# Second layer of a graph network: half 0 of three more blocks by float16 parts

**Trace summary.** How to read it: one execution, slowest core, us unless ns; L and a number is a source line. 1 busy time by engine, 2 the same in 40 slices (tenths; PEclk the granted TensorE clock), 3 DMA queues, 4 the chain that set the end, 5 groups by cost and what they waited for, 6 DMA issues and landing times.

```text
span 234.3 us, 5082 instructions; the slowest of 8 cores (233.1 to 234.3 us)
## 1 busy us (share of the span) xinstructions
PE 215.7 (92%) x1391; PEld 135.4 (58%) x1391; DVE 185.8 (79%) x416; ACT 181.3 (77%) x314; POOL 60.7 (26%) x77
## 2 busy tenths in 40 slices
PE   6899899999989798999999899999999999999930
PEld 5666566666656333444444487775454767888720
DVE  1599899999999799999998495569785865756782
ACT  2699899999986799999998355278977778677451
POOL 3576676777630100000000069000000000000241
PEclk9999999999999999999999999999999999999995
DMA  5974654579100000000000000000000000000013
GB/s 106 281 199 83 222 161 132 137 135 335 79 3 3 0 0 0 1 1 3 0 0 0 0 1 3 0 3 0 0 6 0 0 3 0 1 4 0 0 46 137
DMA packets 6795, 12.21 MB, mean 52 GB/s; under 512 B 880, under 2 KB 2032, under 8 KB 6640
## 3 DMA queue, kind: packets, MB, share of 16 engines
q1 hardware_dynamic: 6624, 11.82, 18.4%
q10 hardware_dynamic: 144, 0.07, 0.1%
HBM read 10.83 MB, written 1.05 MB: 51 GB/s over the span
## 4 chain that ended last, share of the span: by engine, by line
PE 60%; DVE 13%; issue 10%; ACT 9%; DMA 2%; POOL 2%; DVEq 1%; SPq 0%; ACTq 0%; POOLq 0%
PE ps L690 9%; PE ps L837 9%; PE ps L812 4%; PE ps L803 4%; PE ps L804 4%; PE ps L665 3%; ACT store L920 3%; PE ps L663 3%; PE ps L662 3%; DMA x_ring<-x_nbd 2%; PE ps L699 2%; PE ps L698 2%; PE ps L703 2%; DVE chan_st L1151 2%; PE ps L741 2%
## 5 line engine op out<-in xcount | busy, mean ns | idle before, releaser
L1001 ACT ACTIVATE store<-ps,gate_bias 128x256 f32<-128x256 f32 (+2 forms) x78 | 40.4, 562 | 7.6 <-PE ps L837 3.7
L1151 DVE BATCH_NORM_STATS2 chan_st<-store 128x6 f32<-128x512 f32 x63 | 40.3, 677 | 0.0
L920 ACT ACTIVATE store<-ps 128x512 f32<-128x512 f32 x64 | 36.6, 601 | 3.5 <-DVE chan_st L1151 1.6
L948 ACT ACTIVATE store<-store,bn_shift,bn_scale 128x1024 f32<-128x1024 f32 (+1 forms) x33 | 36.7, 1187 | 1.4 <-DVE bn_shift L1131 1.4
L609 POOL TENSOR_TENSOR half_ring<-x_ring,half_ring 128x512 f16<-128x512 f32 x28 | 32.5, 1168 | 14.3 <-ACT half_ring L925 14.3
L690 PE MATMUL ps<-store,w_rows 128*128 128x512 f32 x64 | 30.6, 599 | 2.2 <-ACT store L948 1.4
L587 POOL TENSOR_TENSOR ln_rstd<-ln_var,minus_half 128x4 f32<-128x4 f32 x8 | 8.2, 1022 | 82.3 <-DVE ln_minus_mean L1252 82.2
L837 PE MATMUL ps<-store,lstm_rows 128*128 128x256 f32 (+2 forms) x96 | 28.3, 438 | 0.0
L665 PE MATMUL ps<-agg,w 128*128 128x512 f16 x64 | 24.2, 379 | 0.7 <-DVE agg L1071 0.6
L804 PE MATMUL ps<-store,lstm 128*128 128x256 f16 (+5 forms) x102 | 24.9, 282 | 0.0
L803 PE MATMUL ps<-store,lstm 128*128 128x256 f16 (+5 forms) x102 | 24.6, 283 | 0.0
(11 more groups left out here) (142 smaller groups left out, 405.7 us busy)
## 6 DMA issues: line engine op xcount, KB each, us to landing
x_ring<-x_nbd SPq DMA_DIRECT2D x28, 256.0 KB, 4.5
rows<-x_nbd SPq DMA_DIRECT2D x4, 256.0 KB, 7.9
lstm_rows<-wih_t SPq DMA_DIRECT2D x1, 1024.0 KB, 9.5
lstm_rows<-whh_t SPq DMA_DIRECT2D x1, 768.0 KB, 10.9
out<-rows SPq DMA_DIRECT2D x3, 256.0 KB, 2.6
w_rows<-w_t SPq DMA_DIRECT2D x2, 128.0 KB, 4.8
out<-rows SPq DMA_DIRECT2D x2, 128.0 KB, 2.6
wg_sb<-wg SPq DMA_DIRECT2D x2, 64.0 KB, 3.7
```

Source lines behind the costliest of these rows:

```text
L920: nc.scalar.activation(store[:, h, c * BANK:(c + 1) * BANK], ps[:, CH_BANKS[c % CH_RING][h], :], ACT.Copy).then_inc(chan_stored, 1)
L948: nc.scalar.activation(hidden, hidden, ACT.Relu, bias=bn_shift[:, h:h + 1], scale=bn_scale[:, h:h + 1])\
L1001: nc.scalar.activation(unit_act(n, gate), ps[:, u.banks[j], 0:u.cols], ACT.Tanh if gate == G else ACT.Sigmoid, bias=gate_bias[:, row:row + ...
L1151: nc.vector.bn_stats(chan_st[:, h, c, :], stored)\
```

**Old kernel.**

| what | before |
|---|---|
| time, median of 3 runs | 237.34 us (237.28 to 237.50) |
| the profiled execution | 236.13 us, span 234.3 us on its slowest core |
| TensorE matmul busy | 215.7 us, 92% |
| VectorE busy | 185.8 us, 79% |
| ScalarE busy | 181.3 us, 77% |
| GpSimd busy | 60.7 us, 26% |
| granted TensorE clock, mean | 0.983 to 0.991 on the eight cores |

**Task.**

```python
agg = einsum('nm,bmd->bnd', A_hat, features)       # 128 batches x 128 nodes x 128 channels
x   = agg.reshape(-1, d)
h   = relu(batchnorm(x @ W1.T + b1, g1, be1))      # 256 hidden channels, two halves of 128
out = h @ W2.T + b2                                # the second layer: 256 -> 128 channels
out = batchnorm(out, g2, be2)                      # needs the mean and variance of all rows
x   = layernorm(x0 + out)                          # then a recurrent layer and another layernorm
```

**Change tried.** Blocks 5, 9 and 13 take half 0 by float16 parts too: one more cast on ScalarE, one more subtraction on VectorE, and six float16 matmuls in place of two float32 ones on TensorE, per block. The six slots are handed out in TensorE's order of use to both kinds of user, so that the waits on a slot are worked out from that list. The subtraction stands in VectorE's order behind the statistics of block k - 2 and ahead of the parts of block k + 1, for block k + 2.

```diff
+FIRST_BY_PARTS = (5, 9, 13)
+SLOT_USERS = [user for k in range(len(BLOCKS)) for user in ([(0, k + 1)] if k + 1 in FIRST_BY_PARTS else []) + [(1, k)]]
...
-        def relu16(k, part, chunks):
-
-            slot = relu_slots[k % R_RING]
+        def relu16(k, part, chunks, h=1):
+
+            slot = relu_slots[SLOT_USERS.index((h, k)) % R_RING]
...
+        def wait_slot(eng, h, k):
+
+            number = SLOT_USERS.index((h, k))
+            if number >= R_RING:
+                half, block = SLOT_USERS[number - R_RING]
+                eng.wait_ge(out_summed, chunks_through(block if half == 1 else block - 1))
...
             def first_half(k):
 
+                if k in FIRST_BY_PARTS:
+                    return first_half_by_parts(k)
...
+            def first_half_by_parts(k):
+
+                pe.wait_ge(first_hi_done, FIRST_BY_PARTS.index(k) + 1)
+                for c in chunks_of(k):
+                    wait(pe, out_stats, c - OUT_RING + 1)
+                    acc, hi = ps[:, OUT_BANKS[c % OUT_RING], :], relu16(k, 0, [c], 0)
+                    nc.tensor.matmul(acc, w2_16[:, 0, 0, :], hi, start=True, stop=False)
+                    nc.tensor.matmul(acc, w2_16[:, 1, 0, :], hi, start=False, stop=False)
+                pe.wait_ge(first_lo_done, FIRST_BY_PARTS.index(k) + 1)
+                for c in chunks_of(k):
+                    nc.tensor.matmul(ps[:, OUT_BANKS[c % OUT_RING], :], w2_16[:, 0, 0, :], relu16(k, 1, [c], 0),
+                                     start=False, stop=False)
...
+                if h == 0 and k in FIRST_BY_PARTS:
+                    wait_relu(act, 0, k)
+                    wait_slot(act, 0, k)
+                    nc.scalar.activation(relu16(k, 0, chunks_of(k), 0), hidden, ACT.Copy).then_inc(first_hi_done, 1)
...
+            def first_lo(k):
+
+                if k not in FIRST_BY_PARTS:
+                    return
+                chunks = chunks_of(k)
+                dve.wait_ge(first_hi_done, FIRST_BY_PARTS.index(k) + 1)
+                nc.vector.tensor_tensor(relu16(k, 1, chunks, 0), hidden_columns(0, chunks), relu16(k, 0, chunks, 0),
+                                        ALU.subtract).then_inc(first_lo_done, 1)
...
+                first_lo(k + 2)
                 relu_hi(k + 1)
                 relu_lo(k + 1)
```

More of the change, by code:

```diff
@@ L402, in build_program @@
         relu_lo_done = sem("relu_lo_done")
+        first_hi_done, first_lo_done = sem("first_hi_done"), sem("first_lo_done")
         out_summed, out_stats = sem("out_summed"), sem("out_stats")
@@ L949, in _ @@
                     .then_inc(relu_done[h], 1)
+                if h == 0 and k in FIRST_BY_PARTS:
+                    wait_relu(act, 0, k)
+                    wait_slot(act, 0, k)
+                    nc.scalar.activation(relu16(k, 0, chunks_of(k), 0), hidden, ACT.Copy).then_inc(first_hi_done, 1)
                 if h == 1 and hi_by(k) == "act":
                     wait_relu(act, 1, k)
-                    if k >= R_RING:
-                        act.wait_ge(out_summed, chunks_through(k - R_RING))
+                    wait_slot(act, 1, k)
                     nc.scalar.activation(relu16(k, 0, chunks_of(k)), hidden, ACT.Copy).then_inc(relu_hi_done["act"], 1)
@@ L1168, in relu_hi @@
                 wait_relu(dve, 1, k)
-                if k >= R_RING:
-                    dve.wait_ge(out_summed, chunks_through(k - R_RING))
+                wait_slot(dve, 1, k)
                 nc.vector.tensor_copy(relu16(k, 0, chunks_of(k)), hidden_columns(1, chunks_of(k)))\
```

**Estimate beforehand.** The prediction took VectorE's last statistics to bound the second layer: 3.4 us of subtractions, partly filling gaps, end them about 1.3 us late, while TensorE's 1.3 us saving turns into waits for banks. Predicted 238.6 us, range 237.6 to 239.5.

**After the run.** The kernel now needs 1.4% more time.

| what | before | after |
|---|---|---|
| median time | 237.31 us (236.50 to 237.50, 4 runs) | 240.14 us (239.58 to 240.67, 4 runs) |
| ratio of the times, 95% interval | | 1.0139 (1.0107 to 1.0171) |
| span of the profiled execution, slowest core | 234.3 us | 238.9 us |
| second-layer stage, each of the eight cores | 52.54 to 52.55 us | 55.47 to 55.56 us |

The change made the kernel slower by 1.4%, 3.3 us by the ratio and 2.8 us between the medians. The stage of the last line is the time from the start of VectorE's second `bn_shift` (the first batch norm is ready) to the start of its third (the second batch norm is ready), from its timeline on each core. It is 2.93 us longer, and on all cores alike to 0.1 us, while the start of the stage differs from core to core by 1.3 us in the profile before and 2.8 us in the one after.

The account below looks back on a forecast made before the run.

Parts of the forecast that it names:

- TensorE paces the chain, and by parts a block saves it 0.43 us, 1.3 us in all: Second layer: TensorE sets the pace at 3.01 us a block; half 0 falls from 1.72 to about 1.30 us in three blocks.
- VectorE's three subtractions cost 3.4 us, partly fill gaps, and the end comes about 1.3 us later: Second layer, VectorE: each added subtraction holds it 1.14 us; the last statistics, which the batch norm awaits, end about 1.3 us late.
- ScalarE's three casts hardly delay the end, since it is idle for 4.65 us before its next work: Second layer, ScalarE: three added casts of about 1.06 us each fit its 4.65 us of idle time and hardly delay the end.
- VectorE's gaps of 2.5 us are room for the subtractions, at best all of it: VectorE from 88.5 us to the last statistics: gaps total 2.5 us; even with all filled, those statistics end 0.9 us later.
- The strongest way to the other side: From 110 us on, subtractions fit VectorE's hidden waits, so TensorE's 1.3 us come off: 236.0 us; faster by over 0.2% had chance 0.08.

**Why the prediction was right in its direction and wrong in its cause and size.**

The main cause is ScalarE. The change adds three casts to its work in the second-layer stage (from the first batch norm being ready to the second), and they push its later casts of the other half back, the one for block 14 by 3.55 us (from 36.85 to 40.40 us of the stage). VectorE waits for that cast, so its statistics of block 13 start 3.53 us later. TensorE may write a bank (the place where a chunk's sums are built) again only when the statistics of the chunk six before are done, so for the last block it waits for these, and the stage ends 2.93 us later, after 0.60 us of slack. In a kernel with the three casts alone, no subtraction added and TensorE's work as before, the stage took 55.49 us, as with the whole change (55.48 us), against 52.55 us before.

The prediction's steps, one by one:

- *TensorE paces the chain, and by parts a block saves it 0.43 us, 1.3 us in all.* The durations held (1.72 us for a float32 half, 0.22 us for a float16 matmul). What it is worth is less: in a kernel with TensorE's float16 matmuls alone, no cast and no subtraction added, the stage fell by 0.62 us, since from there on VectorE's statistics hold the last block's bank. In the whole change it brings nothing, as forecast: the stage is as long as in the kernel with the casts alone, which lacks TensorE's saving and the subtractions, and in both its end stands 8.33 us behind the statistics of block 13. No run takes TensorE's saving alone out of the change.
- *VectorE's three subtractions cost 3.4 us, partly fill gaps, and the end comes about 1.3 us later.* For VectorE by itself this was right: with the three subtractions alone the stage grew by 1.35 us. In the whole change it does not show, for the subtractions then lie in the time in which VectorE waits for ScalarE.
- *ScalarE's three casts hardly delay the end, since it is idle for 4.65 us before its next work.* This step failed: with the casts alone the stage grew by 2.94 us. The idle time stands behind the stage; within it at most 0.15 us lie between one instruction of ScalarE and the next, and some of them, the casts for every second block, are what VectorE waits for. What counts is when those results are ready, not when ScalarE is done with everything. The signs were in the timelines before. Two of VectorE's gaps carried ScalarE's name (0.42 us at block 4, 0.17 us at block 14), and between its first relu and its last cast ScalarE's own timeline shows no wait. The cast for block 14, VectorE's wait for it, and the statistics of block 13, before the change:

```profile
116.43 1.06 ACT L955 ACTIVATE agg<-store 128x1024 f16<-128x1024 f32 x1
117.59 1.23 DVE L1181 TENSOR_TENSOR agg<-store,agg 128x1024 f16<-128x1024 f32 x1 [0.17 <-ACT agg L955]
123.20 1.29 DVE L1186 BATCH_NORM_STATS2 late_st<-ps 128x6 f32<-128x512 f32 x2
```

- *VectorE's gaps of 2.5 us are room for the subtractions, at best all of it.* This has the same slip in it. A gap that is a wait for ScalarE moves back with ScalarE: ahead of block 4's subtraction it was 0.42 us before and 0.45 us after the change, though a new subtraction of 1.2 us stands right ahead of it. With the subtractions alone that gap did fill.
- *The strongest way to the other side* was that VectorE could hide the subtractions. In the whole change it does hide them, but in waits that the casts made, so nothing is gained.

The direction was no mere luck, since the subtractions alone already lose 1.35 us of the stage. But the forecast of 238.6 us fits the path on which only VectorE delays the end; the measured 240.14 us came by way of ScalarE, which costs 2.93 us of the stage. The loss in the whole time is 2.8 us between the medians and 3.3 us by the ratio (2.5 to 4.1 us), which agrees with the stage; no run says more of the difference.

The slots handed out in a new order did not matter as far as the runs show: the kernel with TensorE's part alone uses the new order too, and its statistics of block 13 start at 43.60 us, 43.62 us before.

**What to carry to other kernels.**

In this stage three engines were busy nine tenths of the time or more (TensorE 98%, VectorE 92%, ScalarE 90%), and work added to one was paid for where another engine needed its result, not out of the idle time at the stage's end. For such a stage, list for each engine that gets work the last result before the stage's end that another engine waits for, and move it by the work added ahead of it, less the gaps of its own that can fill. Here the largest shift (3.53 us at VectorE's statistics, by way of ScalarE) less the slack there (0.60 us) gave the loss, and not the sum with VectorE's own shift (1.95 us with the subtractions alone). This is shown for one stage of one kernel. A gap that another engine's name ends is not free time if that engine gets work too.

**What the runs showed of the hardware.**

A cast on ScalarE is 1.06 us long in the profile, but three of them moved the next ones by 3.55 us, 1.18 us each. Relus one behind the other start 1.13 us apart, overlapping a little (four in 4.62 us, the last of 1.23 us). A cast that waits for the relu just ahead of it and for a free slot starts about 1.37 us after that relu, 0.14 us behind its end; the first added cast, which waits for the relu alone, starts 0.09 us behind the relu's end. The next relu starts 0.96 us after the cast.

In the kernel that gives the three casts to GpSimd, a cast took 1.04 us beside instructions of VectorE that read PSUM, about as long as on ScalarE. It took 2.12 us when it started together with a subtraction of VectorE from SBUF, and 1.53 us when it started beside a cast of VectorE; and the subtraction behind that cast of VectorE took 1.87 us in place of 1.22 us. The cast of 2.12 us ended 0.90 us behind the end of the subtraction that it started with, the one of 1.53 us 0.91 us behind the end of VectorE's cast, and the subtraction of 1.87 us, which started during GpSimd's cast, ended 1.07 us behind the end of that. That reads as one waiting for the other, rather than both running at a lower pace; the lengths are alike on all eight cores, to 0.02 us, but three casts in one kernel are all there is to go by. The Trainium skill, "SBUF — State Buffer", section "Who interferes with whom", says that an instruction of VectorE with two inputs in SBUF contends with one of GpSimd that reads SBUF, and that the pair of ports they share is locked for a whole instruction; the 2.12 and the 1.87 us agree with it. By it the third cast, beside statistics from PSUM and a short subtraction with one input there, should be undisturbed, and at 1.04 us it was the shortest.
